# First attention stage: three slots of two PSUM banks in place of two slots of three

**Profiler page.** One profiled execution on the slowest core, in us unless ns is written; L12 is line 12 of the kernel. 1 busy time (PEld: TensorE's weight loads), 2 busy tenths in 40 slices (PEclk: granted clock), 3 DMA queues, 4 the chain that ended last, 5 costly groups with the idle time before them and its releaser, 6 DMA issues. The chain is left out here.

```text
span 5837.1 us, 94104 instructions
## 1 busy us (share of the span) xinstructions
PE 4721.8 (81%) x32404; PEld 3427.3 (59%) x32404; DVE 3057.0 (52%) x9450; ACT 2916.2 (50%) x6727; POOL 363.0 (6%) x491
## 2 busy tenths in 40 slices
PE   6777777777777777772819999999979999997998
PEld 4555555555555555562716666666645555555776
DVE  4666666666666666650035555555534444444444
ACT  4656556565665656640315545555535555554222
POOL 0000000000000000004151111111100000000000
PEclk8888988888998888866959999999989999997999
DMA  0000000000000000101210000000000000000001
GB/s 12 9 9 9 9 5 8 8 8 9 8 8 6 8 8 9 43 1 54 75 40 1 0 0 0 0 0 0 0 5 5 5 4 4 5 5 15 0 0 29
DMA packets 115142, 61.65 MB, mean 11 GB/s; under 512 B 50848, under 2 KB 108960, under 8 KB 114976
## 3 DMA queue, kind: packets, MB, share of 16 engines
q1 hardware_dynamic: 108960, 46.23, 3.1%
q0 software_dynamic: 6016, 13.64, 0.8%
HBM read 26.06 MB, written 18.87 MB: 8 GB/s over the span
## 5 line engine op out<-in xcount | busy, mean ns | idle before, releaser
L564 ACT ACTIVATE s_root<-s_dist 128x512 f32<-128x512 f32 x960 | 743.6, 809 | 947.1 <-PE s_dist L484 944.7
L637 DVE BATCH_NORM_STATS2 s_st<-s_w 128x6 f32<-128x512 f32 (+7 forms) x2048 | 774.8, 446 | 821.3 <-ACT s_w L572 821.3
L484 PE MATMUL s_dist<-s_step_hi,ident_h 128*128 128x512 f16 (+7 forms) x2048 | 368.8, 319 | 597.4 <-DVE s_step_hi L653 597.4
L572 ACT ACTIVATE s_w<-s_root 128x512 f32<-128x512 f32 x1152 | 639.4, 628 | 0.0
L484 PEld LDWEIGHTS s_dist<-s_step_hi,ident_h 128*128 128x128 f16 x2048 | 169.7, 105 | 745.3 <-DVE s_step_hi L653 661.3
L1464 ACT ACTIVATE mla_att<-mla_scores,mla_peak 128x128 f32<-128x128 f32 (+1 forms) x1024 | 340.3, 429 | 476.8 <-DVE mla_peak L1536 476.8
L1474 ACT ACTIVATE gqa_attT<-gqa_scores 128x512 f32<-128x512 f32 x384 | 208.4, 594 | 585.8 <-PE gqa_scores L1427 585.8
L1536 DVE TENSOR_REDUCE mla_peak<-mla_scores 128x4 f32<-128x1024 f32 (+1 forms) x192 | 234.8, 1223 | 492.4 <-PE mla_scores L1417 492.4
L474 PE MATMUL s_dist<-s_kT,s_qM 128*128 128x256 f32 (+7 forms) x2048 | 421.3, 362 | 11.3 <-DMA s_qM<-s_qT 11.3
L1464 ACT ACTIVATE gqa_att<-gqa_scores,gqa_peak 128x128 f32<-128x128 f32 (+1 forms) x1024 | 417.1, 443 | 22.2 <-DVE gqa_peak L1536 22.2
L1759 PE MATMUL mla_scores<-mla_kM,mla_qT 128*128 128x512 f32 x768 | 384.2, 623 | 13.0 <-DMA mla_kM<-mla_kT 13.0
(11 more groups left out here) (242 smaller groups left out, 8168.0 us busy)
## 6 DMA issues: line engine op xcount, KB each, us to landing
s_qM<-s_qT SPq DMA_DIRECT2D x512, 8.0 KB
mla_kM<-mla_kT SPq DMA_DIRECT2D x512, 8.0 KB
slots<-s_slot_zeros SPq DMA_DIRECT2D x8, 640.0 KB, 6.8
s_rows<-slots SPq DMA_DIRECT2D x40, 128.0 KB, 2.1
done<-s_res POOLq DMA_DIRECT2D x40, 128.0 KB, 2.2
s_xin<-in_L_attn_x SPq DMA_DIRECT2D x32, 128.0 KB, 2.3
s_xres<-in_L_attn_x SPq DMA_DIRECT2D x32, 128.0 KB, 2.1
s_w<-in_L_ffn_W SPq DMA_DIRECT2D x16, 256.0 KB, 3.4
```

What stands on the lines that cost most here:

```text
L484: last = pe.matmul(interleaved(dist[s], bank)[:, pos:pos + keys, :], identity[:, :], broadcast_middle(values[:, 2 * group:2 * group + 2], ...
L564: act.activation(root[s][:, part], dist[s][:, part], ACT.Abs_reciprocal_sqrt)\
L572: act.activation(w[s][:, part], root[s][:, part], ACT.Square).then_inc(w_ready[s], 1)
L637: last = dve.bn_stats(st[s][:, 2 * group:2 * group + 2, :].rearrange("p h c -> p (h c)"), w[s][:, at:at + 2 * keys_of(b)])
```

**Starting point.**

| what | before |
|---|---|
| time, median of 3 runs | 5831.39 us (5823.41 to 5834.03) |
| profiled execution, its own time | 5838.71 us |
| span of the profile | 5837.1 us |
| PE busy | 4721.8 us (81%) |
| PE weight load busy | 3427.3 us (59%) |
| DVE busy | 3057.0 us (52%) |
| ACT busy | 2916.2 us (50%) |
| first stage, slices of 146 us | the first 17 of 40 |
| PE, DVE and ACT busy in those slices, in tenths | 6 to 7, 6, 4 to 6 |
| TensorE clock granted in those slices, in tenths | 8 to 9 |

**Reference program.**

```python
def stieltjes_attention(Q, K, V, scale, causal, q, num_iter):   # q = 1, num_iter = 4
    s = einsum('bhnd,bhmd->bhnm', Q, K) * scale
    s_masked = where(mask, s, -1e+30)
    lam = s_masked.max(-1) + 1.0
    for _ in range(num_iter):
        d = maximum(lam[..., None] - s, EPS)
        w = where(mask, d ** (-q), 0.0)
        f = w.sum(-1) - 1.0
        fp = -q * where(mask, d ** (-q - 1.0), 0.0).sum(-1)
        lam = lam - f / fp
    p = where(mask, 1 / maximum(lam[..., None] - s, EPS), 0.0)
    return einsum('bhnm,bhmd->bhnd', p / p.sum(-1, keepdims=True), V)
x = layernorm(x + attention(x))   # then a routed FFN, a second attention, a latent attention with a second routed FFN
```

**Change tried.** Three slots of two banks replace two of three. A bank holds one half of the heads (two groups of four) of one set of row blocks, so a chunk is row blocks (7), (6, 0), (5, 1) or (4, 2) of one image, and block 3 of both images shares a chunk: nine chunks per pair, three per slot, in the same 21 steps. The three slots stand two phases apart. The scores are made by contractions over 64 partitions at row positions 0 and 64 of the array in place of contractions over 128; the mask is added by one product per bank in place of one per row block and head half; the reduction negates and covers both banks of a row block, and the `+ 1.0` of lambda is the bias of the root; the root is one instruction over both banks, after both have been moved. The output buffer `om` is kept for both images of the pair.

```diff
-LONG = [(0, 0, 7), (1, 0, 6), (1, 224, 0), (2, 0, 5), (2, 192, 1)]
-CHUNKS = [[(bank, pos, b, 0) for bank, pos, b in LONG],
-          [(0, 0, 4, 0), (0, 160, 2, 0), (1, 0, 3, 0), (1, 128, 3, 1), (2, 0, 4, 1), (2, 160, 2, 1)],
-          [(bank, pos, b, 1) for bank, pos, b in LONG]]
-LONG_ORDER = [7, 6, 0, 5, 1]
-SHORT_ORDER = [4, 2, 3]
-ROW_ORDER = LONG_ORDER + SHORT_ORDER
-
-SLOTS, USES = 2, 3
+ROWS_OF = [(7,), (6, 0), (5, 1), (4, 2), (3, 3)]
+ROW_ORDER = [b for rows in ROWS_OF[:4] for b in rows] + [3]
+SHARED = 4
+
+SLOTS, USES = 3, 3
 NEWTON = 4
 LENGTH = NEWTON + 3
 STEPS1 = USES * LENGTH
-OFFSETS = (0, 3)
-
-TASKS = [[(0, 0), (0, 2), (1, 1)], [(0, 1), (1, 0), (1, 2)]]
-
-TURN_X, MAKE_QK, UNTANGLE, PROJECT_OUT, MAKE_V = 3, 4, 5, 6, 7
-HALF_STEPS = 11
+OFFSETS = (0, 2, 4)
+
+
+SEQUENCE = [(0, 0), (0, 1), (0, 2), (0, 3), (0, SHARED), (1, 0), (1, 1), (1, 2), (1, 3)]
+CHUNKS_PER_PAIR = len(SEQUENCE)
+
+TURN_X, MAKE_QK, UNTANGLE, PROJECT_OUT, MAKE_V = range(5)
+JOB_STEPS = [{3: TURN_X, 4: MAKE_QK, 6: UNTANGLE, 7: PROJECT_OUT, 8: MAKE_V},
+             {14: TURN_X, 15: MAKE_QK, 18: UNTANGLE, 19: PROJECT_OUT, 20: MAKE_V}]
+TAIL_STEPS = 8
...
+    def rows_at(chunk):
+
+        at = 0
+        for r, b in enumerate(ROWS_OF[chunk]):
+            yield r, b, at
+            at += keys_of(b)
+
+    def units_of(chunk):
+        return 4 * len(ROWS_OF[chunk])
...
+    def slot_tasks(i, step, first, tail, lag):
 
         for s in range(SLOTS):
-            local = step - OFFSETS[s]
+            local = step - OFFSETS[s] - lag
             back = 1 if local < 0 else 0
             if first and back or tail and not back:
                 continue
             j, phase = divmod(local + back * STEPS1, LENGTH)
-            ahead, chunk = TASKS[s][j]
-            yield s, i * USES + (j - USES * back), i * 2 + (ahead - 2 * back), ahead, chunk, phase
+            at = j * SLOTS + s
+            yield s, i * USES + (j - USES * back), i - back, at, *SEQUENCE[at], phase
+
...
+            def score(pair, s, u, chunk):
+
+                for v in range(2) if chunk == SHARED else (u,):
+                    pe.wait_ge(k_ready, pair * 2 + v + 1)
+                    pe.wait_ge(q_spread[v], (pair + 1) * 16 * H)
+                for r, b, at in rows_at(chunk):
+                    keys = keys_of(b)
+                    v = r if chunk == SHARED else u
                     for t in range(2):
...
-            def score(n, u, s, chunk, spreads):
-
-                pe.wait_ge(k_ready, n + 1)
-                pe.wait_ge(q_spread[u], spreads * 16 * H)
-                for group, (bank, pos, b, mu) in enumerate(CHUNKS[chunk]):
-                    keys = keys_of(b)
-                    out = interleaved(dist[s], bank)
-                    for t in range(2):
-                        m = mu * 2 + t
-                        pe.matmul(out[:, pos:pos + keys, t], qM[u][:, m, b, :, :].rearrange("p g q -> p (g q)"),
-                                  kT[u][:, 0:keys], start=(pos == 0 and t == 0), stop=False, skip_group_check=True)
-                    last = pe.matmul(out[:, pos + keys - QB:pos + keys, :], c["ident_bf"][:, :],
-                                     broadcast_last(far[:, :], 2), start=False, stop=False, skip_group_check=True)
+                        for mu in range(2):
+                            dims = slice(mu * 64, mu * 64 + 64)
+                            pe.matmul(interleaved(dist[s], mu)[:, at:at + keys, t],
+                                      qM[v][dims, t, b, :, :].rearrange("p g q -> p (g q)"), kT[v][dims, 0:keys],
+                                      start=(r == 0 and t == 0), stop=False, tile_position=(mu * 64, 0),
+                                      skip_group_check=True)
+                diagonals = [at + keys_of(b) - QB for r, b, at in rows_at(chunk)]
+                first, apart_by = diagonals[0] // QB, (diagonals[-1] - diagonals[0]) // QB
+                for mu in range(2):
+                    out = dist[s][:, mu * BANK:(mu + 1) * BANK].rearrange("p (e k t) -> p e k t", k=QB, t=2)
+                    if apart_by:
+                        out = out[:, first::apart_by, :, :]
+                    else:
+                        out = out[:, first:first + 1, :, :]
+                    last = pe.matmul(out.rearrange("p e k t -> p e (k t)"), c["ident_bf"][:, :],
+                                     broadcast_middle(far2[:, :], len(diagonals)),
+                                     start=False, stop=False, skip_group_check=True)
                 last.then_inc(scores_ready[s], 1)
 
             def move(s, chunk, identity, values, ready):
 
-                for group, (bank, pos, b, mu) in enumerate(CHUNKS[chunk]):
-                    keys = keys_of(b)
-                    last = pe.matmul(interleaved(dist[s], bank)[:, pos:pos + keys, :], identity[:, :],
-                                     broadcast_middle(values[:, 2 * group:2 * group + 2], keys),
-                                     start=False, stop=False, skip_group_check=True)
-                    if ready is not None and ends_bank(chunk, group):
-                        last.then_inc(ready, 1)
+                for mu in range(2):
+                    for r, b, at in rows_at(chunk):
+                        keys = keys_of(b)
+                        unit = (r * 2 + mu) * 2
+                        last = pe.matmul(interleaved(dist[s], mu)[:, at:at + keys, :], identity[:, :],
+                                         broadcast_middle(values[:, unit:unit + 2], keys),
+                                         start=False, stop=False, skip_group_check=True)
+                if ready is not None:
+                    last.then_inc(ready, 1)
 
...
             def roots(k, s):
-                for j, part in enumerate((slice(0, BANK), slice(BANK, 3 * BANK))):
-                    act.wait_ge(dist_ready[s], k * 3 + (1 if j == 0 else 3))
-                    act.activation(root[s][:, part], dist[s][:, part], ACT.Abs_reciprocal_sqrt)\
-                        .then_inc(root_ready[s], 1)
+                act.wait_ge(dist_ready[s], k + 1)
+                act.activation(root[s][:, :], dist[s][:, :], ACT.Abs_reciprocal_sqrt, bias=c["ones"][:, 0:1])\
+                    .then_inc(root_ready[s], 1)
 
             def squares(k, s):
-                for bank in range(3):
+                act.wait_ge(root_ready[s], k + 1)
+                for bank in range(2):
                     part = slice(bank * BANK, (bank + 1) * BANK)
-                    if bank < 2:
-                        act.wait_ge(root_ready[s], k * 2 + 1 + bank)
                     act.activation(w[s][:, part], root[s][:, part], ACT.Square).then_inc(w_ready[s], 1)
 
...
+                for r, b, at in rows_at(chunk):
+                    rows = dist[s][:, :].rearrange("p (m k t) -> p m t k", m=2, t=2)[:, :, :, at:at + keys_of(b)]
+                    last = dve.tensor_reduce(lam[s][:, 4 * r:4 * r + 4].rearrange("p (m t) -> p m t", m=2), rows, AX.X,
+                                             ALU.min, negate=True)
+                last.then_inc(lam_ready[s], 1)
 
             def moments(use, s, chunk, phase):
 
                 k = use * NEWTON + phase - 1
-                for group, (bank, pos, b, mu) in enumerate(CHUNKS[chunk]):
-                    if pos == 0:
-                        dve.wait_ge(w_ready[s], k * 3 + bank + 1)
-                    at = bank * BANK + 2 * pos
-                    last = dve.bn_stats(st[s][:, 2 * group:2 * group + 2, :].rearrange("p h c -> p (h c)"),
-                                        w[s][:, at:at + 2 * keys_of(b)])
+                for mu in range(2):
+                    dve.wait_ge(w_ready[s], k * 2 + mu + 1)
+                    for r, b, at in rows_at(chunk):
+                        unit = (r * 2 + mu) * 2
+                        at = mu * BANK + 2 * at
+                        last = dve.bn_stats(st[s][:, unit:unit + 2, :].rearrange("p h c -> p (h c)"),
+                                            w[s][:, at:at + 2 * keys_of(b)])
                 return last
```

More of the change, by code:

```diff
@@ L177, in stage1 @@
     kT = [sb(f"kT{u}", [P, N]) for u in range(2)]
-    qM = [sb(f"qM{u}", [P, 4, BLOCKS, 4, QB]) for u in range(2)]
+    qM = [sb(f"qM{u}", [P, 2, BLOCKS, 4, QB]) for u in range(2)]
     vX = [sb(f"vX{u}", [P, 8, 4, VW]) for u in range(2)]
[L182 to L197, removed]
+    root = [sb(f"root{s}", [P, 2 * BANK]) for s in range(SLOTS)]
+    w = [sb(f"w{s}", [P, 2 * BANK]) for s in range(SLOTS)]
+    wT = [sb(f"wT{s}", [P, 2 * BANK]) for s in range(SLOTS)]
+    lam = [sb(f"lam{s}", [P, 8]) for s in range(SLOTS)]
+    st = [sb(f"st{s}", [P, 8, 3]) for s in range(SLOTS)]
+    sumw = [sb(f"sumw{s}", [P, 8]) for s in range(SLOTS)]
+    smm = [sb(f"smm{s}", [P, 8]) for s in range(SLOTS)]
+    sumw2 = [sb(f"sumw2{s}", [P, 8]) for s in range(SLOTS)]
+    inv = [sb(f"inv{s}", [P, 8]) for s in range(SLOTS)]
+    step_at = [sb(f"step{s}", [P, 8]) for s in range(SLOTS)]
```

(118 more changed lines are left out.)

62 lines of the change are left out of this document (10 added, 52 removed).

**Estimate beforehand.** The first stage was taken as bound by latency, the chain of one Newton step: 7.2 x 6.4 / 7.7 = 6.0 us plus 0.4 of collisions, saving 0.8 us x 344 = 270 us, so 5565 us, range 5440 to 5690.

**Effect.** Change in run time: -4.4%.

| | time, median (lowest to highest) | ratio to before, 95% interval |
|---|---|---|
| before | 5829.09 us (5823.41 to 5834.03, 4 runs) | |
| after | 5565.78 us (5556.07 to 5598.26, 4 runs) | 0.9562 [0.9532, 0.9593] |

The change saves 263 us, 4.5%. The profiled execution took 5566.52 us and its span is 5564.9 us, 272.2 us less than the span of before.

What follows compares the result with a forecast made beforehand.

Steps and rivals of the forecast that it cites:

- The mechanism: First stage: one slot's Newton chain sets the step; three slots of two banks shorten it, saving 0.8 us x 344 = 270 us.
- the chain's cut: One Newton step of one slot in the first stage: about 6.4 instead of 7.7 us with two banks.
- the start: First stage before the change: about 2,480 us for 344 steps, 7.2 us each.
- the collisions: Two slots share Newton in five steps of seven, adding 0.4 us per step.
- short operations: Short DVE operations ending each Newton step, 1.3 us of the chain, not cut by the change.
- 0.8 us more on DVE per step: Added Newton steps and normalisations, less some short operations and reductions: about 0.8 us on 4.5 busy, DVE at 5.3.
- Scores and masks: Row-tile scores and fewer mask products take work off PE, helping where PE holds the next step up; counted little.
- The other side: Three slots' short operations queue on DVE, root's wait for both banks exposed: 7.5 us steps, about 5930 us; slower 0.05.

**Why the prediction was right.**

The forecast was 5565 us, range 5440 to 5690; measured were 5565.8 us. The mechanism was right. That the median agrees to a microsecond is luck: the chain's cut was forecast too large by the rows, the start and the collisions too small, and three effects (row tiles, bias, clock) were given no number; these partly cancel.

**The main cause.** The first stage is set by the chain of one Newton step (products, root, squares, statistics, short operations), and the change makes that chain cover two PSUM banks in place of three while a third slot keeps the number of steps at 344. A step fell from 7.39 to 6.62 us, and 0.77 x 344 = 265 us is the gain. With the row tiles, the merged masks and the bias all undone the kernel took 5615.75 us against 5834.94, so 219 us stay with the three slots of two banks and what comes with them: one root per chunk, scores and masks that take 406 us of PE in place of 524, and a clock of 0.92 in place of 0.89. How much of the 219 us each of these is was not measured.

**The chain.** The forecast scaled the chain by its parts, from 7.7 to 6.4 us in the timeline and so from 7.2 to 6.0 us per step. (It speaks of a third off all but the short operations; its own terms, 6.4 to 5.1 us, are a fifth.) The 7.7 us were read from a step at the low clock (granted 0.52 over its products): its first five products took 1.41 us, and the like five of the next step, at a granted 1.00, 0.82 us. So 1.9 us stood in the sum for the products of two banks, and 1.09 us were measured; in bare steps at the high clock the chain went from 6.34 to 5.49 us, 0.85 less where the forecast had 1.2. The direction holds on the whole stage: with only two slots of two banks, and PE kept busy by products of zeros where it would wait, a step took 5.86 us, where two slots of three banks with such products took 7.31. That difference also holds the row tiles, merged masks and bias, and a third less work per step; by work alone the step would have come to two thirds of 7.31, 4.9 us.

**Collisions, too small.** The forecast added 0.4 us per step for slots that meet on an engine. Three slots of two banks took 6.62 us per step against 5.86 with two slots kept busy by products of zeros, and 6.85 us when kept busy too, so the third slot costs 0.76 to 0.99 us. That is still cheap: half as much work again per step for 13 to 17% more time.

**The start, too low.** The forecast took 7.2 us per step from a stage said to end at 2,480 us; its last image is added at 2570.9 us, and a step takes 7.39 us. Too low at both ends by 0.2 us, this left the difference, 0.8 forecast and 0.77 measured, nearly untouched.

**DVE.** The forecast put 0.8 us more on DVE per step; its busy time went from 0.623 x 7.39 = 4.60 to 0.775 x 6.62 = 5.13 us, 0.53 more. The 1.33 us per chain of short operations was their span with the gaps; DVE was busy for 1.15 us of it. That is about 0.1 of the 0.3 us; the rest was not traced. DVE came to 77% of the stretch and was not full.

**Scores and masks, counted little.** PE's time for the scores went from 421.3 to 215.2 us. With the scores alone put back to contractions over 128, it was 378.2 us, so the two row tiles of 64 make 378.2 to 215.2, 1.76x. The Trainium skill ("TensorEngine Tiling (Array Packing)", section Theoretical Speedup) gives up to 2x for a contraction of 64 or less; the trace agrees, 1.76x. The kernel with the scores put back took 5626.2 us, 60 us more. The forecast counted that little; taken alone it is almost a quarter of the gain. Merging the masks took nothing off PE by itself: 41.6 us merged, 39.7 us apart. Such prices do not add up: row tiles, merged masks and bias undone together cost 50 us.

**The bias, left out.** A root over 1024 elements took 1113 ns with the bias operand and 1023 ns in a kernel without it. The Trainium skill ("ScalarE: Activation LUTs", section What ACT_TABLE_LOAD costs) says that a bias read from a pointer operand of one value per partition adds about 93 ns; the 90 ns here agree. That root is on the chain. With PE kept busy by products of zeros in both, the kernel with the addition back on DVE and no bias took 5602.95 us and the one with the bias 5642.20: the bias costs 39 us when the clock is held up (0.98 and 0.97). Yet taken away with nothing else, it brought 5692.54 us, 127 us more than the kernel after, and the granted clock of the stage fell from 0.94 to 0.85. The products of zeros took 90 us off that kernel, so the excess goes with the clock. Why the clock falls there, and not with row tiles, merged masks and bias undone together (0.92), is open.

**The other side.** The forecast's way to a slower kernel was a step of 7.5 us by queues on DVE and by the root's wait for both banks. Queues there are, in the price of the third slot, but DVE's wait for the squares fell from 256.5 to 101.5 us in 800 us of the stage. The root's wait for both banks cost next to nothing: it starts 1.09 us after the first product, where the root over one bank started 1.07 us after it in a step at the same clock before.

**A higher clock as the cause.** The stage's clock rose from 0.89 to 0.94 with the change. The forecast did not speak of it. In the kernel before, products of zeros raised it to 0.96 without any other change, and the time fell by 29 us. They also brought 27.6 us of new idle time on PE, so the clock itself gave up to some 57 us (an estimate: the sum of the two, as if all of that idle time lay on the chain). With such products in the kernels before and after, at clocks of 0.96 and 0.97, the change still saves 162 us (5804.53 to 5642.20). So the clock is a part of the 263 us and not the main one; its exact share is open, as the products of zeros cost the two kernels different amounts.

**What to carry to other kernels.**

Where no engine is full and the same engines wait for each other in a ring, first write down the chain of one turn of the ring from the timeline: fewer elements per turn and one more independent chunk in flight can shorten the time even where they add instructions; here DVE and ACT did more work than before. Read the chain from a step at the clock that most steps have. The price of one more chunk comes from how often two chunks want the same engine; here it was 0.76 to 0.99 us on a step of 5.86. When a part is tested alone in such a kernel, look at the granted TensorE clock beside its time: taking a 90 ns cost off the chain made the kernel 127 us slower, until PE was kept busy. And look at what a filler brings along before reading the clock's worth from it.

**What the runs showed of the hardware that had not been expected.**

- The granted clock of this stage lay between 0.65 and 0.98 in the kernels measured. Two slots of two banks, PE idle for 2.7 us ahead of the step shown, had 0.65 and 6.86 us per step; eight products of zeros per wait brought 0.97 and 5.86 us, and 7188.81 us became 6619.47. So products of zeros raised the clock here.
- Four products of zeros ahead of each wait of PE sped up the kernel that adds the 1 on DVE by 90 us (clock 0.85 to 0.98) and slowed the kernel after by 76 us (0.94 to 0.97). In the slowed one PE stood thirteen times with nothing to wait for that the profile shows, 45.2 us in all, and the DMA queue that the page calls instruction carried 170 packets in place of 50.
- 512 mask products, one behind the other, took 39.7 us of PE, and 288 merged ones of up to twice the columns 41.6 us; standing between the score products, as in the kernel before, the 512 took 103.1 us.
- A bias operand adds 90 ns to each root of 1024 elements (1113 against 1023 ns).
